# Two filler matmuls ahead of image 1's key projection in the second layer

### What is the reference?

```python
x = x + _L0_conv_ref(_gn(x), w_qkv, b_qkv, w_proj, b_proj)   # windows of 8x8 pixels, 12 heads
x = x + _L1_conv_ref(_gn(x), Wq, Wkv, Wo, bo)                # 3x3 neighbours, 8 heads

def _L1_conv_ref(x, Wq, Wkv, Wo, bo):
    q = _conv1x1(x, Wq)
    k, v = jnp.split(_conv1x1(x, Wkv), 2, axis=1)
    ...
    dots = jnp.stack([jnp.einsum('bhdxy,bhdxy->bhxy', q, k_pad[:, :, :, i:i + H, j:j + W]) for i, j in offsets], axis=-1) * SCALE
    attn = jax.nn.softmax(dots, axis=-1)
    out = sum((attn[:, :, None, :, :, w_idx] * v_pad[:, :, :, i:i + H, j:j + W] for w_idx, (i, j) in enumerate(offsets)))
    return _conv1x1(out.reshape(B, INNER, H, W), Wo) + bo[None, :, None, None]
```

### What does the change do?

One call is put between image 1's first exclusion and its key projection. It adds two of the filler matmuls, into bank (1, 3), which `project_queries1(1)` overwrites afterwards. Nothing else is touched.

```diff
             score1(0, 0)
             score1(0, 1)
             exclude1(1, 0)
+            keep_awake(2, bank(1, 3))
             project_keys1(1)
             project_queries1(1)
             project_values1(0)
```

### What did one profiled run look like?

The page is one execution under the profiler, slowest core; times in us unless marked ns, Lnnn a source line. Parts: engine busy times, 40 slices in busy tenths (PEclk is TensorE's granted clock), DMA queues, the critical chain, the costliest instruction groups (busy, mean ns, idle before and its releaser), DMA issues.

```text
span 47.7 us, 1680 instructions; the slowest of 8 cores (45.4 to 47.7 us)
## 1 busy us (share of the span) xinstructions
PE 42.2 (88%) x711; PEld 30.2 (63%) x711; DVE 27.6 (58%) x82; ACT 18.5 (39%) x45; POOL 14.5 (30%) x44
## 2 busy tenths in 40 slices
PE   2998999999859999999999997999999999976800
PEld 1325538766749688668948784896659996846300
DVE  1834281644999999356567759940098332493620
ACT  0578900035595693475031300507905265302300
POOL 4396368999300000000146044401800054000000
PEclk9999999999999999999999999755555555999999
DMA  0352740000000000000000000000000000000041
GB/s 0 61 188 22 213 120 1 0 0 0 14 0 0 0 0 14 0 0 7 0 14 0 0 0 0 0 0 14 0 0 0 0 0 0 14 0 0 1 123 41
DMA packets 1254, 1.01 MB, mean 21 GB/s; under 512 B 384, under 2 KB 1248, under 8 KB 1248
## 3 DMA queue, kind: packets, MB, share of 16 engines
q1 hardware_dynamic: 992, 0.72, 6.0%
q10 hardware_dynamic: 256, 0.20, 1.3%
HBM read 0.72 MB, written 0.20 MB: 19 GB/s over the span
## 4 chain that ended last, share of the span: by engine, by line
PE 57%; DVE 17%; POOL 11%; DMA 5%; issue 3%; ACT 1%; DVEq 1%
PE ps L618 46%; PE ps L772 8%; DVE top L480 6%; DMA xin<-in_x 5%; POOL vx L308 4%; POOL kx L306 3%; DVE xh L458 2%; PE ps L705 2%; DVE qx L490 2%; DVE stats L443 2%; PE ps L791 1%; DVE top L517 1%; POOL xh L307 1%; DVE qa L487 1%; POOL rs L268 1%
## 5 line engine op out<-in xcount | busy, mean ns | idle before, releaser
L618 PE MATMUL ps<-const-bfloat16-1.0 128*128 128x512 bf16 x17 | 7.4, 568 | 0.9 <-PEq L923 0.9
L268 POOL TENSOR_TENSOR rs<-mv,power 96x1 f32<-96x1 f32 x4 | 2.2, 550 | 14.5 <-DVE mv L453 14.5
L618 PE MATMUL ps<-kx,q 32*32 32x120 f32 (+1 forms) x192 | 5.0, 334 | 0.0
L283 POOL COPY vx<-v 60x512 f32<-60x512 f32 x4 | 2.5, 625 | 7.1 <-ACT v L376 7.0
L517 DVE TENSOR_REDUCE top<-ps 128x8 f32<-128x480 f32 x4 | 2.6, 654 | 3.5 <-PE ps L618 3.3
L618 PEld LDWEIGHTS ps<-const-bfloat16-1.0 128*128 128x128 bf16 x17 | 2.2, 137 | 3.3 <-issue 3.3
L480 DVE TENSOR_REDUCE top<-ps 128x6 f32<-128x384 f32 x8 | 3.9, 550 | 0.6 <-POOL vx L318 0.6
L618 PEld LDWEIGHTS ps<-kx,q 32*32 32x32 f32 (+1 forms) x192 | 3.2, 129 | 1.2 <-issue 0.8
L380 ACT ACTIVATE p<-less 128x480 f32<-128x480 f32 x4 | 2.4, 599 | 4.1 <-DVE less L521 4.1
L618 PE MATMUL ps<-late_s,halo 96*64 96x64 f32 (+1 forms) x64 | 3.9, 317 | 0.0
L772 PE MATMUL ps<-next_s,p 128*124 128x128 f32 x16 | 3.9, 409 | 0.0
(11 more groups left out here) (84 smaller groups left out, 71.6 us busy)
## 6 DMA issues: line engine op xcount, KB each, us to landing
late_s<-in_late SPq DMA_DIRECT2D x1, 241.0 KB, 3.0
next_s<-in_next SPq DMA_DIRECT2D x1, 162.0 KB, 2.5
early_s<-in_early ACTq DMA_DIRECT2D x1, 98.0 KB, 2.5
xin<-in_x ACTq DMA_DIRECT2D x1, 96.0 KB, 2.7
xin<-in_x SPq DMA_DIRECT2D x1, 96.0 KB, 2.3
out_dram<-y SPq DMA_DIRECT2D x1, 96.0 KB, 1.7
out_dram<-y SPq DMA_DIRECT2D x2, 48.0 KB, 1.6
hot_s<-in_hot SPq DMA_DIRECT2D x1, 4.0 KB, 2.5
```

What stands on the lines that cost most here:

```text
L268: pool.tensor_tensor(rs[layer][i][:, :], mv[layer][i][:, 1:2], power[:, :], ALU.pow).then_inc(rstd[layer][i], 1)
L283: pool.tensor_copy(vx1[i][rows, :, :, :, at:at + D1].rearrange("p s t g d -> p (s t g) d"), v1[i][rows, :, :, :, :].rearrange("p s t g d - ...
L618: return pe.matmul(out_, lhsT, rhs, start=start, stop=stop)
```

### How long did it take before?

| | before |
|---|---|
| median of 3 runs | 49.84 us |
| the profiled execution's own time | 49.77 us |
| span of its slowest core | 47.7 us (cores: 45.4 to 47.7) |
| mean granted TensorE clock, cores | 0.882 to 0.891 |
| TensorE matmuls busy | 42.2 us, 88% of the span, x711 |
| VectorE busy | 27.6 us, 58%, x82 |
| ScalarE busy | 18.5 us, 39%, x45 |
| GpSimd busy | 14.5 us, 30%, x44 |

### What happened to the run time?

Run time went down by 7.7%.

The median fell from 49.83 us (4 runs, 49.52 to 50.02) to 46.02 us (4 runs, 45.83 to 46.09): a ratio of 0.9235, with a 95% interval of 0.918 to 0.929. The profiled execution took 46.05 us, its slowest core 43.9 us.

What follows compares the result with a forecast made beforehand. TensorE's half clock was taken to bound a 10.2 us stretch; held throughout, 49.84 - 3.2 + 0.1 = 46.7 us. The forecast was 47.8 us, between that and 48.2 us for a later fall, range 46.5 to 50.1 us.

Steps and rivals of the forecast that it cites:

- After the fall TensorE's clock is the bound: From the fall to half clock until near 40.7 us, 10.2 us, TensorE is nearly always busy and its clock sets the time.
- The fillers cost 0 to 0.1 us: Ahead of image 1's key projection, two fillers take about 0.44 us, mostly within the idle 0.36 us, costing 0 to 0.1 us.
- Held throughout, the clock brings 3.2 us, and the time is 46.7 us: Over the 10.2 us stretch, the filled hole keeps the clock up, saving 3.2 of 5.1 us: 46.7 us, chance 0.3.
- The clock may fall one step later, 48.2 us: Clock falls at about 34 us; score stages and first values still run at full speed, gaining 1.7 us: 48.2 us, chance 0.3.
- where it fell before (49.9 us): Clock falls about 1.2 us after the hole, as in the kernel before: 49.9 us, chance about 0.4.
- into the closing projections (50.4 us): Clock falls anyway or later, into the closing projections, and fillers delay the key projection by 0.40 us and more: 50.4 us.
- The hole alone may not be the cause: The idle 0.36 us before image 1's key projection may not cause the fall; 0.48 us near 13.9 us brought none.

### Why was the prediction wrong in size and right in direction?

**The main cause.** The two fillers add work of the whole array just ahead of the point where the throttle took half of the clock away, and with it TensorE keeps 2.4 GHz to the end of its work. All 64 core executions of the changed kernel, on two occasions, had a mean granted clock of 0.99 or more; of those of the kernel before, measured beside the experiments, 4 of 152 had. With the full clock the stretch from image 1's key projection to the last weighing takes 7.86 us instead of 11.73, which is 3.87 us, and the kernel went from 49.83 to 46.02 us, 3.81 less. The Trainium skill, "TensorE: Matmul & The Clock Gate", section "What's actually happening", says that this gate knows two states, 1.2 and 2.4 GHz, and follows TensorE's recent activity. The traces agree: windows stood at 0.50 or 1.00, but for those in which it changed.

**"After the fall TensorE's clock is the bound": right.** In the kernel before it was busy for nearly all of the 10.2 us at half clock. The step by step account, from start to start of each stage, before and after: the first projections 1.13 and 1.11 us, image 0's values 1.90 and 1.07, the first transposes with the wait behind them 1.05 and 1.05, image 1's first scores 0.98 and 0.58, the exclusion 0.51 and 0.31, the second scores 0.97 and 0.58, image 1's values 1.90 and 1.07, eight transposes 1.90 and 1.02, the first weighing 0.61 and 0.49, the last transposes 0.78 and 0.58.

**"The fillers cost 0 to 0.1 us": right.** They cost 0.02 us on the slowest core, since they lie in a wait of 0.36 us for VectorE that was there anyway.

**"Held throughout, the clock brings 3.2 us, and the time is 46.7 us": the mechanism was right, the term too small.** This is the step that failed. The term measured 3.87 us, and this difference of 0.67 is nearly all that parts 46.7 from 46.02. The estimate took 1.9 us off the 5.1 that half of the stretch comes to, for work of other engines that does not shrink and for new holes; what stayed was only 1.2 us. There was one new hole of weight, 0.39 us of waiting for ScalarE's copy of image 1's queries; it used up the whole gain of one set of transposes. The rest is that TensorE's own stages came down by less than half, as the values from 1.90 to 1.07 us. VectorE's and ScalarE's steps of image 0 otherwise ran beside matmuls of image 1 and the reverse, so eight of the ten stages came down clearly, the heaviest three by 0.83, 0.83 and 0.88 us.

**"The clock may fall one step later, 48.2 us": did not occur.** It had a chance of 0.3 and drew the predicted time to 47.8. Nor did it fall where it fell before (49.9 us) or into the closing projections (50.4 us). A new hole of 0.39 us did open ahead of image 1's first scores, and the clock stood at 1.00 through it.

**"The hole alone may not be the cause": right, but the wrong conclusion was drawn.** The idle 0.36 us ahead of the key projection was doubted as the cause, since a longer one earlier had brought no fall, and this was taken for a reason to give 0.4 to no effect at all. But the fillers do more than fill the hole: they add work, and the work is what acts. With the hole filled by 16 tiny matmuls of 32x32 weights and 16 columns, TensorE was busy without a break, and the kernel took 49.86 us, with the mean clock of 78 of 80 core executions under 0.90. With the two fillers 2 us earlier and the hole open, 23 of 32 kept the clock, and with one filler instead of two 35 of 48. And with two fillers of the same length whose weights were 32x32 instead of 128x128, only 10 of 32 kept it, at a median of 49.89 us. The Trainium skill's "TensorE: Matmul & The Clock Gate", section "Why this matters for your kernels", advises avoiding long idle gaps of TensorE in the middle of a kernel. Short gaps did not suffice here: in the kernel before the clock fell behind a gap of only 0.36 us, and with the 16 tiny matmuls on a core that had no idle time there at all.

**What failed in all.** The lower end of the range, 46.5 us, rested on the undersized 3.2 us, and the point was put between two cases where the outcome could only be one of them. The case that came true was named, with a time of 46.7 us and a chance of 0.3.

**What stays open.** What exactly is weighed was not isolated. Rows and columns of the array were changed together, so that their shares are unknown. Nor is it shown why the same fillers hold 23 of 32 core executions in one place and all in another. The moment of the fall differs from core to core: in the profiled execution of the kernel before it lay 0.3 us behind the start of image 1's key projection on one core and 1.1 us behind it on another. So a filler in one place can run before the fall on one core and behind it on another: with the two fillers behind the key projection one core's clock fell before they began and another's while they ran. That this makes the scatter is likely and not shown. And with one filler holding 35 of 48, the margin of the two is not known either, beyond 64 of 64.

### What carries over to other kernels?

Where the granted clock falls in the middle of a busy stretch, price it as a whole: here half a clock over 10.2 us cost 3.87 us, while two fillers of the full array in a wait that existed anyway cost 0.02. Take fillers that use the whole array: two with 32x32 weights held the clock on 10 of 32 core executions, two with 128x128 weights on 64 of 64. A TensorE that the profile shows busy with small tiles can still lose its clock. And look where the clock falls on every core before placing them, for the place differed by 0.8 us between the cores. On several cores judge by each core's clock and not by the median, for with one filler 35 of 48 core executions were held and the kernel still took 48.99 us.

### What did the runs show of the hardware that was not expected?

A TensorE that is busy in every window can lose its clock: with the hole filled by 16 matmuls of 32x32 weights and 16 columns it was busy for 0.50 of 0.50 us, and the clock was at half about 1 us later. Then, at the half clock, it was busy for 1.00 of each us and still stayed low for about 10 us.

The outcome scatters between cores that run the same program: full clock on 2 of 80, 10 of 32, 35 of 48 and 64 of 64 core executions, as the fillers went from tiny to narrow, to one full one, to two. With eight cores the slowest sets the time, so one filler gave anything from 46.02 to 49.33 us.

The fall is not always of one length. With the fillers behind the key projection, 10 of 32 core executions had a mean clock of 0.96 and spans of 43.5 to 45.4 us: on one of them the clock fell near 28.8 us, before the fillers ran, and came back after 32 us, while on the slowest core of the kernel without fillers it stayed low from about 30.5 to 40.7 us. With the fillers 2 us earlier one core stayed low for about 13.7 us.
